# Moving four slot projections and the first two merges to the head of a chunk in a one-core mixture-of-experts and attention kernel

## What was changed

In chunks 1 to 6 slot 0 of the next chunk is projected in group 0 between the downs and the last ups, slot 1 at the end of group 0, slot 2 at the end of group 1 and slot 3 at the end of group 3 behind `project`. VectorE splits slots 0 and 1 ahead of the first `z` of the chunk, slot 2 behind the second `z`, slot 3 behind the sixth. In chunks 1 to 7 merges 0 and 1 of the chunk before stand in group 1 between the downs and the last ups, no longer behind them. Merges 2 and 3 stay in group 2. Chunk 0 is as it was.

```diff
@@ vector engine, beside(n, u)
                 if n + 1 < CHUNKS:
                     for part in (GATES_AT if n else GATES_FIRST).get(u, ()):
                         gates(n + 1, part)
-                    if u >= 7 and u % 2 == 1 and u <= 13:
+                    if n == 0 and u >= 7 and u % 2 == 1 and u <= 13:
                         split_slots(n + 1, (u - 7) // 2)
+                    if n and u == 1:
+                        split_slots(n + 1, 2)
+                    if n and u == 5:
+                        split_slots(n + 1, 3)
                     if u == 7:
                         gT_read(n + 1, p_c[:])
@@ vector engine, the loop
             for n in range(CHUNKS):
+                if n and n + 1 < CHUNKS:
+                    split_slots(n + 1, 0)
+                    split_slots(n + 1, 1)
                 for u in range(UNITS):
@@ tensor engine, beside(n, g)
-                elif g in (1, 2):
-                    merge_experts(n - 1, 2 * g - 2)
-                    merge_experts(n - 1, 2 * g - 1)
+                elif g == 2:
+                    merge_experts(n - 1, 2)
+                    merge_experts(n - 1, 3)
                 elif g == 3:
                     project(n - 1)
                 if n + 1 < CHUNKS:
-                    if g >= 4:
+                    if n == 0 and g >= 4:
                         slots(n + 1, g - 4)
+                    if n and g in (0, 1, 3):
+                        slots(n + 1, (1, 2, 0, 3)[g])
                     if g == 4:
@@ tensor engine, the loop
                         down(*prev, 0)
                         down(*prev, 1)
+                    if n and g == 0 and n + 1 < CHUNKS:
+                        slots(n + 1, 0)
+                    if n and g == 1:
+                        merge_experts(n - 1, 0)
+                        merge_experts(n - 1, 1)
                     up(n, EU * g + 2)
                     up(n, EU * g + 3)
                     beside(n, g)
```

## The program it belongs to

```python
x = L0_attn_x                                  # 8 x 512 x 128, f32
xn = layernorm(x)
x = x + attention(xn, ...) + experts(xn, ...)

def experts(x):                                # 16 experts of 16 -> 64 -> 16, top 2, per slot
    h = x @ Wm + bm                            # 128 -> 128
    t = h.reshape(rows * 8, 16)                # 8 slots of 16 for every row
    w = softmax(t @ expert_emb)                # 16 gates
    topw, topi = top_k(w, 2)
    hmid = gelu(einsum('td,edi->tei', t, W1) + b1)
    eo = einsum('tei,eio->teo', hmid, W2) + b2
    comb = sum of the two chosen eo, weighted by topw
    return comb.reshape(rows, 128) @ Wo + bo
```

## Where the time went without the edit

| | |
|---|---|
| median of 3 runs | 1753.19 us (1751.28 to 1757.93) |
| profiled execution, its own time | 1758.45 us |
| its span | 1756.7 us |
| mean granted TensorE clock | 0.967 |
| PE busy | 1591.9 us (91%) |
| VectorE busy | 1147.4 us (65%) |
| ScalarE busy | 1058.5 us (60%) |

### Its profile

One profiled execution on the slowest core, in us unless ns is written; L12 is line 12 of the kernel. 1 busy time (PEld: TensorE's weight loads), 2 busy tenths in 40 slices (PEclk: granted clock), 3 DMA queues, 4 the chain that ended last, 5 costly groups with the idle time before them and its releaser, 6 DMA issues.

```text
span 1756.7 us, 56221 instructions
## 1 busy us (share of the span) xinstructions
PE 1591.9 (91%) x23504; PEld 916.4 (52%) x23504; DVE 1147.4 (65%) x2678; ACT 1058.5 (60%) x1953; POOL 520.0 (30%) x411
## 2 busy tenths in 40 slices
PE   4798888896899999999999999999999999999987
PEld 2223333333555665565557565655765575566545
DVE  5766666644576677667766676776667667766744
ACT  2678887773455656655565556465645655564654
POOL 1000000003334324524252343244243423432331
PEclk8889999998799999999999999999999999999999
DMA  3443333333565466545645654565456546545641
GB/s 87 132 153 106 111 109 109 104 126 105 163 213 157 128 177 202 149 123 168 205 125 156 207 160 144 161 208 154 113 177 197 141 132 216 170 140 150 193 126 30
DMA packets 235362, 260.26 MB, mean 148 GB/s; under 512 B 111976, under 2 KB 183272, under 8 KB 234984
## 3 DMA queue, kind: packets, MB, share of 16 engines
q1 hardware_dynamic: 229736, 255.51, 48.2%
q10 hardware_dynamic: 5376, 1.18, 0.4%
HBM read 130.52 MB, written 92.54 MB: 127 GB/s over the span
## 4 chain that ended last, share of the span: by engine, by line
PE 56%; ACT 10%; DVE 5%; issue 2%; DMA 1%; POOL 0%; SPq 0%; DVEq 0%; ACTq 0%; POOLq 0%
PE p_up L1519 16%; PE p_gap L1455 7%; PE p_gap L1434 6%; PE p_down L1498 6%; PE p_gap L1418 5%; PE p_gap L1473 5%; ACT hid L1247 4%; ACT pr L1236 3%; ACT L1247 3%; PE p_gap L1485 3%; PE p_gap L1530 2%; PE p_up L1473 2%; PE p_up L1434 2%; DVE std L1269 1%; DVE pT L1326 1%
## 5 line engine op out<-in xcount | busy, mean ns | idle before, releaser
L1247 ACT ACTIVATE hid<-p_up,cols 128x160 f32<-128x160 f32 (+31 forms) x512 | 330.6, 697 | 469.7 <-PE p_up L1519 468.9
L1203 POOL TENSOR_TENSOR pr<-xa,ker_mask 128x32 f32<-128x32 f32 (+31 forms) x256 | 332.4, 1315 | 492.3 <-DMA xa<-s_scratch 381.8
L420 ACT ACTIVATE e_hid<-p_hid,b1c 128x1024 f32<-128x1024 f32 x256 | 268.7, 1112 | 85.6 <-PE p_hid L718 84.7
L1236 ACT ACTIVATE pr<-pr,nmx 128x80 f32<-128x80 f32 (+31 forms) x512 | 256.3, 502 | 37.8 <-DVE nmx L1351 36.5
L1326 DVE COPY pT<-p_gap 128x512 f32<-128x512 f32 x298 | 201.1, 687 | 92.2 <-PE p_gap L1455 89.1
L1351 DVE CUSTOM_DVE_ANT_0 pr<-p_down,pr 128x80 f32<-128x80 f32 (+31 forms) x512 | 200.1, 428 | 77.9 <-PE p_down L1498 72.8
L1519 PE MATMUL p_up<-ker_rows,w_up 32*64 32x16 f32 (+31 forms) x4096 | 182.8, 411 | 38.1 <-ACT hid L1247 32.6
L1455 PE MATMUL p_gap<-a_ident,pr 128*128 128x128 f32 x1192 | 188.5, 288 | 9.6 <-ACT pr L1236 2.6
L1269 DVE TENSOR_SCALAR std<-p_gap 128x512 f32<-128x512 f32 (+1 forms) x242 | 145.0, 640 | 64.0 <-PE p_gap L1434 61.8
L1455 PEld LDWEIGHTS p_gap<-a_ident,pr 128*128 128x128 f32 x1192 | 133.0, 144 | 88.5 <-issue 38.1
L1498 PE MATMUL p_down<-hid,w_down 64*32 64x16 f32 (+31 forms) x4096 | 174.5, 398 | 1.3 <-DVE nmx L1351 1.0
(11 more groups left out here) (136 smaller groups left out, 1897.7 us busy)
## 6 DMA issues: line engine op xcount, KB each, us to landing
s_scratch<-std SPq DMA_DIRECT2D x112, 512.0 KB, 3.7
gs<-gT_scratch SPq DMA_DIRECT2D x128, 256.0 KB
rot<-raw_sin SPq DMA_DIRECT2D x256, 128.0 KB, 2.9
s_scratch<-std SPq DMA_DIRECT2D x64, 384.0 KB, 2.5
rsb<-r_scratch SPq DMA_DIRECT2D x128, 128.0 KB, 3.2
xa<-s_scratch SPq DMA_DIRECT2D x8, 512.0 KB, 5.4
xa<-s_scratch SPq DMA_DIRECT2D x8, 496.0 KB, 5.3
xa<-s_scratch SPq DMA_DIRECT2D x8, 480.0 KB, 5.6
```

The costliest lines, as they stand in the source:

```text
L420: nc.scalar.activation(hid[:, j % AB], p_hid[:, j % HB], ACT.Gelu, bias=b1c[:, ep:ep + 1])\
L1203: nc.gpsimd.tensor_tensor(pr[:, 2 * s:2 * s + 2, w], xa[:, s % RING, :, wx], ker_mask[:, :, wx], ALU.add)\
L1236: nc.scalar.activation(pr[:, t, keys(ib, t)], pr[:, t, keys(ib, t)], ACT.Exp, scale=-1.0, bias=nmx[:, t:t + 1], accum_out=sums[:, t:t + 1] ...
L1247: nc.scalar.activation(hid[:, t // 2 % 2, two, 0:n_keys], p_up[:, two, 0:n_keys], ACT.Gelu, bias=cols[:, 3:4]).then_inc(gelu_done, 1)
```

## On the chip

The edit cost 0.86% of the run time.

| | before | after |
|---|---|---|
| median | 1754.96 us (1751.28 to 1757.93) | 1769.06 us (1767.37 to 1769.59) |
| ratio after / before | | 1.0086, 95% interval 1.0067 to 1.0105 |
| span of the profiled execution | 1756.7 us | 1767.8 us |

The account below looks back on a forecast made before the run. It took a loop between TensorE and ScalarE, about 5.0 us a group, as the bound. Head -2.4, slot 0 +1.0, slot 3 +0.5, tail -0.3: -1.2 us in six chunks, -7, clock another -1: 1745 us, range 1734 to 1755.

Parts of the forecast that it names:

- slot 3 and its split delay group 3 and the gates by 0.5 us in each chunk: Head of each of six chunks: slot 3 and its VectorE split delay group 3 and the gates, +0.5 us.
- taking a slot out of a tail group gives back 0.1 us: Tail groups: a loop of about 5.0 us without any slot; removing about 1 us of TensorE returns only 0.1 us each.
- filling the idle head spares some of the clock's fall, -1 us, the tail giving back part: Clock falls to 0.50 behind some idle heads; filling them may spare -1 us in all, since thinner tails may fall.
- the head gains 2.4 us by group 3 and slot 0 costs 1.0 us: Chunk head: slot 1 and two merges fill idle TensorE time, -2.4 us by group 3; slot 0 on group 0's loop, +1.0.
- the merges ahead of the ups cost in the last chunk what they save: Last chunk, which has no exponentials: merges placed ahead of the ups cost what they save.
- The named way to slower: Slot 0 and merges starve ScalarE, group 4 gates late, clock drops enter tail: +1.5 us a chunk, 1763 us; slower 0.12.

## Afterwards

### Why the prediction was wrong

It forecast 1745 us, 0.5% faster, and the kernel became 0.86% slower. A chunk of the experts is eight groups of ups, GELU and downs; its first groups are called the head here, groups 4 to 7 the tail. There are two main causes, both in the tail, and the runs show each by taking it away.

- **The gates of the next chunk come late.** Slot 3 is now split on VectorE ahead of the last steps of the gates, in each of six chunks. With only this split moved behind them the kernel took 1755.61 us in place of 1769.06 us (ratio to the kernel before 1.0002, in place of 1.0086).
- **TensorE's clock falls in the tail of chunk 6.** Groups 5 to 7 of that one chunk are left with nothing but ups and downs. The granted clock averages 0.74 from 352 to 381 us, a group takes 6.6 us in place of 5.0 us, and the period around it is 9.5 us longer, some 7 us of it by the clock in the bare groups and behind them. With useless projections added in groups 4 to 7 of this chunk, nothing else changed, the kernel took 1761.91 us, with three of them in groups 5 to 7 it took 1763.77 us, and with the slots of this chunk left at their old places 1759.95 us.

Taken singly the two cures give back 13.5 us and 5 to 9 us, which is more than the 14 us lost. The change also gained, which covers a part of the difference: about 4 us in the heads, the first groups of chunks 2 to 6, where the clock no longer fell. The steps of the prediction, one by one:

- **That slot 3 and its split delay group 3 and the gates by 0.5 us in each chunk.** This step failed, and its size cost most. From the downs of group 3 to those of group 7, chunks 1 to 5 took 20.6 us before. After the change two of them took 21.3 us and three 22.9 us, and 20.4 us each with the split moved: 1.9 us for each chunk on average, not 0.5. Of that 0.9 us is the gates, ready that much later behind the downs of group 3, and the rest is the clock, which fell behind the wait of 2.44 us in three of the five chunks (downs of 3.0 to 3.5 us in place of 1.92 us). The step counted the delay and not what the longer idle time does to the clock.
- **That taking a slot out of a tail group gives back 0.1 us.** Right where the group has other work: with the split moved, the stretch of 20.6 us came to 20.4 us, about the 0.3 us forecast for a chunk. It failed for chunk 6. The step took the tail of one middle chunk for all six. The guards `n + 2 < CHUNKS` leave chunk 6 without transposes, head projection and logits, so there the slot was the only thing beside the loop. Measured there: +1.6 us for each group, not -0.1.
- **That filling the idle head spares some of the clock's fall, -1 us, the tail giving back part.** The sign failed for the sum of the two. The head gave more than was forecast: before, the first two merges took 2.8 to 3.4 us in place of 1.92 us in four of the chunks 2 to 6, after the change 1.90 us in all five, about 4 us in all. The tails gave back more than that: about 5 us in chunks 1 to 5, and some 7 us around the tail of chunk 6, by the kernel with three added projections. The last downs of the expert part ran slow as well in the profiled execution (3.53 us in place of 1.92 us), but so did those of the kernel with the split moved, so this is put down to neither cause.
- **That the head gains 2.4 us by group 3 and slot 0 costs 1.0 us.** This step failed too. In chunk 3, the one it was read from and the one head of the five whose merges ran at full clock before, the stretch from the last downs of a chunk to the downs of group 3 of the next took 24.42 us before and 24.45 us after. The wait of the first z fell from 8.75 to 1.84 us, but the stretch behind group 0 gained 1.6 us by group 2, not 2.4. Group 0 lost 1.5 us, slot 0 about 1.0 of it; slot 1, which was to fill idle time for nothing, waits 1.10 us for the split of slot 0 and adds 0.4. Slot 3 takes the last 0.1 us.
- **That the merges ahead of the ups cost in the last chunk what they save.** The merges moved alone, in all chunks, gave ratio 0.9978 (0.9956 to 0.9999): a small gain over all. The last chunk by itself is not settled: its head took 23.6 us in place of 21.8 us in the profiled executions, but a pair of downs ran slow in both, 3.56 us in the one and 2.84 us in the other.
- **The named way to slower**, the clock's fall moving into the tail and the gates late, 1763 us, had the right parts. It spread them evenly, 1.5 us a chunk, where the last of the six lost far more than the others, and it was given 0.12.

Taking work from TensorE under a period that another engine sets shortened the period by 0.1 us or less here, but in the tail of chunk 6 it lowered the clock, and then TensorE set a longer one.

The Trainium skill, "TensorE: Matmul & The Clock Gate", section "What's actually happening", says that the clock is let through in full or at half according to how busy TensorE has been of late. The trace agrees: a granted clock of 1.00 with the slots in the tail of chunk 6, a mean of 0.74 without. The same page, "A second HAM failure mode: psum-queue depth-cycling", tells of a kernel whose short idle times between groups of matmuls made the clock swing. The trace shows that kind: in the tail of chunk 6 the longest idle time of TensorE before a matmul is 1.07 us, and the downs take 3.2 to 3.6 us.

Open is why the fall begins where it does. In the changed kernel it begins in chunk 6 right behind the wait for the gates, with the slots moved and the merges left one group later. With the split moved it begins behind a wait of 1.53 us, ahead of any bare group, while the same wait and the same order left the downs of chunks 1 to 5 at 1.92 us. So the runs show that the bare groups keep the clock down, and not that they alone start its fall. The kernel with both cures, slot 3 split behind the gates and chunk 6 with its old slots, was not run.

### What to carry to other kernels

Where another engine sets the period, as ScalarE and the loop through it do here, work of TensorE that hides under it is not idle ballast: before it is moved away, look at what is left in each iteration, the last and last but one above all, since guards on n + 1 and n + 2 empty them one after another. When a matmul of unchanged shape takes nearly twice its time, read the granted clock of that stretch, and test the reading by adding useless matmuls: a kernel that gets faster by more work has shown its cause. When work is moved to the head of a chain, count it also on the engine that must read it, against the next thing that engine owes: 1.55 us of split made the gates 0.9 us late here, and the clock doubled the price. And read more than one iteration: the head that the forecast was read from was the only one of five at full clock, so its gain and that of the others came from different things.

### What the hardware showed

Four added projections, about 1 us each, made the kernel 7 us faster (1761.91 against 1769.06 us, ratios 1.0036 and 1.0086). The granted clock averaged 0.74 over 29 us with TensorE counted busy for 23.07 of 29.00 us, and no idle time before a matmul above 1.1 us in it: a busy share of 80% in modelled time did not tell of the low clock, since downs of 3.5 us in place of 1.92 us count as busy for their whole length. Behind the wait of 2.44 us for the gates the downs of chunks 1 to 5 ran slow in three chunks of five in the changed kernel and in four of five in both kernels with added projections; behind a wait of 1.53 us they did so in none.
